# Softmax's front in two SBUF row buffers, with a new step order and new splits of the first input and the last output

## The chip, the cores and the metric

The kernel runs on one core of one Trainium2 chip. The metric is device time in microseconds. Five engines matter: TensorE (PE; weight loads are listed as PEld), VectorE (DVE), ScalarE (ACT), GpSimd (POOL) and SyncE (SP), which issues the DMAs. Each runs its own queue in order; they meet through semaphores.

## The reference

A chain of four layer pairs on `x` of shape [32, 32, 128], each adding to `x`. The change touches the start and the end of the third pair and its long middle:

```python
x = x + L0_ffn(L0_cond(x))
x = x + L1_ffn(L1_cond(x))          # top-2 of 8 experts
x = x + L2_ffn(L2_cond(x))          # L2_cond: 8 gated experts + a shared one
x = x + L3_ffn(L3_cond(x))          # top-2 of 8 experts

def attn_layer(x, Wqkv, qs, ksc, Wo):            # in L2_ffn, 16 heads of 64
    q, k, v = split(x @ Wqkv)                     # by heads
    q = l2norm(q) * qs; k = l2norm(k) * ksc
    q, k = rotary(q), rotary(k)                   # q*cos + rotate_half(q)*sin, scaled
    sim = q @ k.T * 8.0, masked causally          # windows of 32 positions
    return softmax(sim) @ v @ Wo

for i in range(6):                                # DEPTH
    x = attn_layer(shift_tokens(x), ...) + x
    x = ffn_layer(shift_tokens(x), ...) + x       # layer norm, a * gelu(gate) @ W2
```

`l2norm` divides by the norm, bounded from below by 1e-12.

## The kernel before

**Tiling.** The 1024 tokens are kept transposed, 128 features on the partitions, in two halves of 512 columns (`half(buf, j)`). Products that need full precision are split into a high and a low part, and one product is three matmuls. Helpers carry the records: `mm` (L351) every matmul, `activate` (L806) most of ScalarE, `tt` (L1045) and `stt` (L1048) most of VectorE's products, `tt` (L1467) GpSimd's.

**The stages.** The mixing of the second pair is `top2(r1)`. The gated layer runs from about 285 to 445 us in 18 groups (9 experts by two halves). The transformer runs from about 449 us, six layers of 16 steps: a step is one pair of heads in one half, so eight steps are a half (of a layer). Layer 0's first half has no feed-forward beside it; from then on the feed-forward of the half before is spread over the steps of the next half. The layers 1 to 5 are a hardware loop. After the last step a drain of five steps finishes the last pairs, then the last feed-forward, L3_cond and `top2(r3)` follow.

**A step.** Work on a pair of heads is staggered over the steps by `LAGS`: at step k, projection, squares, norms and turn belong to pair k, `front` to pair k-2, exponents and sums to pair k-3, and so on. In the first four steps of a half (`s < TH`), two value products per step stand in the queue as well; the next five carry what `PE_AT`, `ACT_AT` and `DVE_AT` put there, as (step, slot): attention's output, layer norm's centre and variance, gates, ups, down.

The queues in a step, before:
- TensorE: project (6 matmuls), slots 0 and 1, weighted (16 matmuls of `w,region_a`, prob times value), slot 2, scores (64 small ones), slot 3, norms (32 small ones).
- ScalarE: feed-forward, exponents, mask (writes the causal bias into the score banks 4 and 5 with an activate of `const`), squares, values, inverse norms, logs, values, gather.
- VectorE: turned, sums, feed-forward, turn (rotary product and lane shuffle of q and k), feed-forward, `front`, feed-forward.
- GpSimd: shares (probability times reciprocal), then for each of q and k a product and an addition (rotate).

**`front`** (L1311) takes the scores of one pair, four operations on 128x256 after a transpose of the query norms: bound the scores by the inverse key norm (`stt`), multiply by the query factor (`tt`), reduce to minus the maximum, add it (`tt`) into `srow`, which the exponent on ScalarE reads. The first three work in place in the score banks of PSUM. The mask of the next pair, and TensorE's next scores, wait for the fourth (`a_sub`):

```python
stt(s, inv[:, k % 4, :, 0:TH * SEQ], 1.0 / L2_EPS, s, ALU.min, ALU.mult).then_inc(S["a_sm"], 1)
```

**The edges.** At the gated layer VectorE makes the high and low part of `x` and the gated inputs of the first expert, GpSimd the low parts of these; then VectorE splits the second expert's weights (`gated_split(1)`). At the transformer's start VectorE clears `pbd`, fills the shifted columns and splits `y` into high and low parts. Behind the last step `attention_out(l, 1, 0, HP)` multiplies all eight head pairs of the second half with `Wo`.

Of the kernel before, what the change touches and what calls it, by code (L numbers as in the profile page):

```python
# [7 lines left out]
ALU = mybir.AluOpType  # L8
# [38 lines left out]
LAGS = dict(mask=2, logs=1, inverse=2, scores=2, front=2, exps=3, sums=3, shares=3, turned=4, weighted=5, gather=5)  # L47
WEIGHTED_AT = 2
PE_AT = dict(out=((3, 3), (4, 1), (4, 3), (4, 3)), centre=(5, 0), var=(5, 3), gates=((6, 2), (6, 3), (6, 3)), ups=((6, 3), (7, 0), (7, 3)), down=(7, 3))
ACT_AT = dict(square=(5, 4), scale=(6, 2), gates=(7, 0), high=(7, 5), v=(12, 5), qk0=(13, 5), qk1=(2, 5))  # L50
DVE_AT = dict(attended=(5, 0), apply=(5, 4), ups=((6, 4), (7, 2), (7, 2)), out=(7, 4))
# [37 lines left out]
def program(nc, x_d, ids_d, types_d, const_d, small_d, w0_d, k16_d, k8_d, ew_d, l1_d, gw_d, l2_d, l3_d, out_d):  # L89
    with ExitStack() as ctx:  # L90
# [53 lines left out]
        srow, prob, probn, probt = (sb(n, UN * SEQ) for n in ("srow", "prob", "probn", "probt"))  # L144
        pbd = w0[:, 0:2 * UN * P]
# [203 lines left out]
        def _(pe):  # L349
# [352 lines left out]

            def between(l, k, slot):
                if k >= STEPS:
                    return
# [27 lines left out]
            def layer(l, first=0, end=STEPS):  # L733
                for k in range(first, end):
                    if k < STEPS:
                        project(l, k)
                    between(l, k, 0)
                    between(l, k, 1)
# [5 lines left out]
                    between(l, k, 2)  # L744
                    if live(l, k, "scores"):
                        scores(*of(l, k, "scores"))
                    between(l, k, 3)
                    if k < STEPS:
                        norms(l, k)
# [11 lines left out]
            attention_out(l, 1, 0, HP)  # L761
# [42 lines left out]
        def _(act):  # L804
# [62 lines left out]
            top2(r1)  # L867

# [13 lines left out]
            high(GU * FC - 1)  # L882
            for j in range(NH):
                act.wait_ge(S["c2_out"], j + 1)
                activate(half(v, j), bank(6 + j), ACT.Copy).then_inc(S["c2_v"], 1)

# [7 lines left out]
            def exponents(l, k):  # L894
                act.wait_ge(S["a_sub"], l * STEPS + (k + 1))
                if after(l, k, 1):
                    act.wait_ge(S["a_pn"], l * STEPS + k)
                activate(prob[:, :], srow[:, :], ACT.Exp).then_inc(S["a_p"], 1)

            def mask(l, k):  # L900
                if after(l, k, 1):
                    act.wait_ge(S["a_sub"], l * STEPS + k)
                else:
                    act.wait_ge(S["a_bits"], 1)
                activate(ps[:, 4 * HALF:6 * HALF].rearrange("p (h n) -> p h n", h=2)[:, :, 0:TH * SEQ],
                         part(const, CONST, "causal").unsqueeze(1).to_broadcast([P, 2, TH * SEQ]), ACT.Copy)\
                    .then_inc(S["a_mk"], 1)
# [75 lines left out]
            def steps(l, first, end):  # L983
                for k in range(first, end):
                    feed_forward(l, k, 0)
                    feed_forward(l, k, 1)
                    feed_forward(l, k, 2)
                    feed_forward(l, k, 3)
                    if live(l, k, "exps"):
                        exponents(*of(l, k, "exps"))  # L990
                    if live(l, k, "mask"):
                        mask(*of(l, k, "mask"))
                    if k < STEPS:
                        squares(l, k)
                    if k < STEPS and k % HP < TH:
                        values(l, k // HP, 2 * (k % HP))
                    if live(l, k, "inverse"):
                        inverse_norms(*of(l, k, "inverse"))
                    if live(l, k, "logs"):
                        norm_logs(*of(l, k, "logs"))  # L1000
                    feed_forward(l, k, 4)
                    if k < STEPS and k % HP < TH:
                        values(l, k // HP, 2 * (k % HP) + 1)
# [4 lines left out]
            nc.scalar.preload_act_table_set("natural_log_exp_and_others")  # L1008
# [34 lines left out]
        def _(dve):  # L1043
# [139 lines left out]
            def top2(r):  # L1183
# [43 lines left out]
                for g in range(FIRST_BY_DVE - 1, NH * E):  # L1227
# [13 lines left out]
            top2(r1)  # L1241

            def gated_in(e):
                if e >= 2:
                    dve.wait_ge(S["c2_u"], (e - 1) * NH * FC)
                for j in range(NH):
                    if e == 0:
                        dve.wait_ge(R1["add"], (E - 1) * NH + j + 1)
                        nc.vector.tensor_copy(half(x_high, j), half(x_res, j)).then_inc(S["c2_xh"], 1)
                        dve.wait_ge(S["c2_xh"], j + 1)  # L1250
                        tt(half(x_low, j), half(x_res, j), half(x_high, j), ALU.subtract).then_inc(S["c2_xl"], 1)
                    gate = gate_c[:, e * ROWS + j * HR:e * ROWS + (j + 1) * HR]
                    tt(by_row(half(xgs[:, e % 2, :], j)), by_row(half(x_res, j)), per_row(gate), ALU.mult)\
                        .then_inc(S["xg_whole"], 1)
                    dve.wait_ge(S["xg_whole"], XG_MIXED + e * NH + j + 1)
                    nc.vector.tensor_copy(half(xg_high[:, e % 2, :], j), half(xgs[:, e % 2, :], j)).then_inc(S["xg_high"], 1)

            gated_in(0)
            gated_in(1)
            gated_split(1)  # L1260
            for n, at in SPLITS.items():
                if at >= SPLIT_AT:
                    dve.wait_ge(S["in_w" + n], 16)
                    a, b = l2_parts["w" + n]
                    nc.vector.tensor_copy(w_high[:, a:b], l2w[:, a:b]).then_inc(S["split_h"], 1)
            for g in range(GU):
                e, j = divmod(g, NH)
                for c in range(FC):
# [11 lines left out]
            def split_shifted(l, j):  # L1280
                high, low = half(xs_high, j), half(xs_low, j)
                if isinstance(l, int) and l == 0:
                    nc.vector.tensor_copy(high[0:DH, :], half(v, j)[0:DH, :]).then_inc(S["a_xh"], 1)
# [27 lines left out]
            def front(l, k):  # L1311
# [6 lines left out]
                units = s.rearrange("p h (t k) -> p h t k", k=SEQ)  # L1318
                stt(s, inv[:, k % 4, :, 0:TH * SEQ], 1.0 / L2_EPS, s, ALU.min, ALU.mult).then_inc(S["a_sm"], 1)
# [78 lines left out]
            def steps(l, first, end):  # L1398
                if first == 0:
                    cosines(l)  # L1400
                for k in range(first, end):
                    if live(l, k, "turned"):
                        turned(*of(l, k, "turned"))
                    if live(l, k, "sums"):
                        sums(*of(l, k, "sums"))
                    feed_forward(l, k, 0)
                    feed_forward(l, k, 1)
                    if k < STEPS:
                        turn(l, k)
                    feed_forward(l, k, 2)  # L1410
# [5 lines left out]
            link(nc.vector.memset(pbd, 0.0))  # L1416
            dve.wait_ge(S["c2_v"], 1)
# [5 lines left out]
            link(nc.vector.memset(by_row(xs[DH:P, :])[:, :, 0:1], 0.0))  # L1423
# [41 lines left out]
        def _(pool):  # L1465
# [99 lines left out]
            for n, at in SPLITS.items():  # L1565
                if at >= SPLIT_AT:
                    split_weights(0, n)
# [129 lines left out]
```

## Time and profile before

| what | value |
| --- | --- |
| median of 3 runs | 1306.22 us (1303.14 to 1308.14) |
| profiled execution | 1304.98 us, its span 1303.2 us, mean granted clock 0.962 |
| PE / DVE / ACT / POOL busy | 92% / 74% / 54% / 64% of the span |
| steady stretch of the transformer | 498 to 1161 us |

A row of the timeline gives start and duration in us, engine, line, operation, output<-inputs by tile name, shapes, and in brackets the idle time just ahead of it with what ended it. In a table by windows each engine has busy us and, in brackets, its instructions; PEclk is the share of full speed that TensorE was granted.

### The profile page before, as it was taken

What the parts mean: (1) busy time and instruction counts of PE and PEld (TensorE: products, weight loads), DVE (VectorE), ACT (ScalarE), POOL (GpSimd) and SP (SyncE); (2) the same over time, 40 slices, a digit from 0 to 9 for tenths busy, and PEclk for the clock granted to TensorE, in tenths of its full rate; (3) what the DMA queues carried; (4) which work ended last, traced back from release to release, by engine and by line L of the source; (5) the groups of instructions that cost most, each with busy time, mean ns of one, the idle gap of its engine ahead of it and who ended that gap; (6) DMA issues with size and microseconds to landing.
All of it is one profiled execution on the core that took longest, in us unless ns stands there. A gap on an engine that the chain in (4) does not pass through costs nothing.

```text
span 1303.2 us, 35701 instructions
## 1 busy us (share of the span) xinstructions
PE 1203.4 (92%) x14162; PEld 800.6 (61%) x14162; DVE 958.7 (74%) x1979; ACT 702.5 (54%) x1317; POOL 833.2 (64%) x690
## 2 busy tenths in 40 slices
PE   8899999978999888999989998999899989996687
PEld 4586758767787656565646565656556555653465
DVE  2583458876777678797888887888788887882476
ACT  1002058854555456765656666666566756661475
POOL 0243433246888799887778687878787878760043
PEclk9897999989999989999999999999999999997799
DMA  8001000030110001211211221122112211101000
GB/s 353 1 1 49 25 1 1 1 147 26 49 49 25 1 10 26 49 38 34 58 31 37 44 63 31 23 52 53 35 31 45 51 36 34 40 15 17 1 1 17
DMA packets 111842, 52.14 MB, mean 40 GB/s; under 512 B 105528, under 2 KB 105656, under 8 KB 111056
## 3 DMA queue, kind: packets, MB, share of 16 engines
q1 hardware_dynamic: 111696, 49.97, 14.4%
q8 instruction: 120, 1.97, 0.6%
q14 instruction: 26, 0.21, 0.1%
HBM read 36.83 MB, written 0.52 MB: 29 GB/s over the span
## 4 chain that ended last, share of the span: by engine, by line
PE 71%; DVE 9%; issue 7%; ACT 6%; POOL 5%; DMA 1%; SPq 0%; POOLq 0%; ACTq 0%; DVEq 0%
PE ps L351 71%; ACT scratch L806 3%; POOL x_res L1467 2%; ACT region_h L806 1%; POOL ghid_low L1467 1%; DVE scratch L1045 1%; DVE srow L1045 1%; POOL scratch L1467 1%; DVE ps L1045 1%; DVE smax L1325 1%; DVE y L1048 1%; DVE ps L1048 1%; POOL region_h L1467 0%; DMA w<-in_w 0%; ACT norm L806 0%
## 5 line engine op out<-in xcount | busy, mean ns | idle before, releaser
L806 ACT ACTIVATE scratch<-ps 128x512 f32<-128x512 f32 x310 | 176.4, 593 | 190.8 <-PE ps L351 169.9
L1467 POOL TENSOR_TENSOR ghid_low<-region_h,ghid_high 128x512 fp32r<-128x512 f32 x94 | 129.8, 1409 | 121.7 <-ACT ghid_high L806 120.4
L1467 POOL TENSOR_TENSOR scratch<-scratch,trig 128x512 f32<-128x512 f32 x96 | 123.0, 1281 | 42.9 <-DVE scratch L1309 42.9
L806 ACT ACTIVATE region_h<-ps 128x512 f32<-128x512 f32 x144 | 85.5, 596 | 117.4 <-PE ps L351 115.6
L1467 POOL TENSOR_TENSOR swp_odd<-swp_odd,trig 128x512 f32<-128x512 f32 x96 | 123.0, 1281 | 39.6 <-DVE swp_odd L1309 39.1
L1467 POOL TENSOR_TENSOR x_res<-x_res,scratch 128x512 f32<-128x512 f32 x48 | 64.8, 1354 | 120.5 <-DVE scratch L1048 88.4
L351 PEld LDWEIGHTS ps<-w,region_a 128*64 128x64 f32 x1536 | 85.2, 140 | 57.8 <-issue 56.6
L351 PE MATMUL ps<-w,region_a 128*64 128x128 f32 x1536 | 109.0, 285 | 10.2 <-DMA w<-probt 9.1
L351 PE MATMUL ps<-xs_high,w_high 128*128 128x512 f32 x192 | 89.5, 466 | 22.5 <-issue 13.8
L806 ACT ACTIVATE ghid_high<-region_h 128x512 fp32r<-128x512 f32 x168 | 101.7, 627 | 0.0
L351 PE MATMUL ps<-scratch,const 128*32 128x64 f32 (+1 forms) x3096 | 92.6, 256 | 7.9 <-DVE scratch L1309 5.0
L1467 POOL TENSOR_TENSOR xg_low<-scratch,xg_high 128x512 fp32r<-128x512 f32 x34 | 51.8, 1532 | 72.1 <-DVE xg_high L1129 68.0
L351 PE MATMUL ps<-region_h,l2w 128*128 128x512 f32 x192 | 93.2, 621 | 1.2 <-ACT region_h L806 0.8
L1467 POOL TENSOR_TENSOR probn<-prob,srec 128x256 f32<-128x256 f32 x96 | 59.2, 617 | 53.5 <-DVE srec L1338 53.5
L806 ACT ACTIVATE prob<-srow 128x256 f32<-128x256 f32 x97 | 40.1, 414 | 94.8 <-DVE srow L1045 94.7
L351 PEld LDWEIGHTS ps<-scratch,const 128*32 128x32 f32 (+1 forms) x3096 | 49.1, 107 | 64.7 <-issue 42.1
L351 PE MATMUL ps<-scratch,l2w 128*128 128x512 f32 x144 | 77.0, 636 | 5.9 <-ACT scratch L806 3.6
L1045 DVE TENSOR_TENSOR ghid_low<-region_h,ghid_high 128x512 fp32r<-128x512 f32 x82 | 56.1, 723 | 32.6 <-ACT ghid_high L806 32.6
L351 PE MATMUL ps<-xs_high,w_low 128*128 128x512 f32 x192 | 79.4, 414 | 0.0
L351 PE MATMUL ps<-xs_low,w_high 128*128 128x512 f32 x192 | 78.6, 421 | 0.0
L1045 DVE TENSOR_TENSOR region_h<-ps,trig 128x512 f32<-128x512 f32 x96 | 65.3, 680 | 12.4 <-ACT scratch L806 9.5
L1309 DVE STREAM_SHUFFLE swp_odd<-ps 128x512 f32<-128x512 f32 x96 | 71.3, 742 | 0.0
(223 smaller groups left out, 3174.2 us busy)
## 6 DMA issues: line engine op xcount, KB each, us to landing
l2w<-in_l SPq DMA_DIRECT2D x24, 512.0 KB, 4.3
region_a<-in_gw SPq DMA_DIRECT2D x9, 768.0 KB, 4.3
w<-probt SPq DMA_DIRECT2D x192, 32.0 KB
w<-probt_odd SPq DMA_DIRECT2D x192, 32.0 KB, 1.9
region_b<-in_l SPq DMA_DIRECT2D x1, 4612.0 KB, 25.4
region_a<-in_ew SPq DMA_DIRECT2D x2, 2048.0 KB, 12.7
l2w<-in_l SPq DMA_DIRECT2D x6, 576.0 KB, 5.0
region_b<-in_l SPq DMA_DIRECT2D x1, 2068.0 KB, 7.8
```

The costliest lines, as they stand in the source:

```text
L351: return nc.tensor.matmul(out, lhsT, rhs, start=start, stop=stop, **kw)
L806: return nc.scalar.activation(out, in_, func, **kw)
L1045: return nc.vector.tensor_tensor(out, a, b, op)
L1048: return nc.vector.scalar_tensor_tensor(out, a, s, b, op0, op1)
L1309: nc.vector.stream_shuffle(swp[k % 2][:, q, :], b, SWAP).then_inc(S["a_swp"], 1)
L1325: nc.vector.tensor_reduce(smax[:, :].rearrange("p (h t) -> p h t", h=2), units, AX.X, ALU.max, negate=True).then_inc(S["a_mx"], 1)
L1467: return nc.gpsimd.tensor_tensor(out, a, b, op)
```

## The change

- **`front`** writes the first operation's result into an SBUF row buffer, one of two by the pair's parity: `srow`, or a piece of `w0` (its rows read `w` in the trace). The second to fourth operation work in that buffer. The mask and `scores_ready` wait for the first operation. `front` itself now waits for the exponent of two pairs before.
- **Order of a step.** The tables have new places. TensorE has the weighted product between slots 0 and 1, the scores between 1 and 2; the odd value product moves behind the scores. ScalarE has exponents and mask behind the first feed-forward place, logs and inverse norms (now of the same pair) ahead of the value copies. VectorE has sums behind the first feed-forward place.
- **Last output.** In the drain, `attention_out` is issued in pieces of 2, 2, 1, 1, 1 head pairs, one per step; one pair is left.
- **First input.** ScalarE makes `x_high` of the gated layer; the first half's input is made between the last two `weigh` of `top2(r1)`, where the split of the second expert's weights and the memset of `pbd` now stand too. The transformer's `v` and `qk0` weights are split on VectorE in the gated layer's last two groups, low parts too (GpSimd made them before). The activation table is loaded ahead of the transformer's first copies, and ScalarE makes the unshifted half of `xs_high` in layer 0.

```diff
-WEIGHTED_AT = 2
+WEIGHTED_AT = 1
-DVE_AT = dict(attended=(5, 0), apply=(5, 4), ups=((6, 4), (7, 2), (7, 2)), out=(7, 4))
+DVE_AT = dict(attended=(5, 1), apply=(5, 4), ups=((7, 0), (7, 3), (7, 3)), out=(7, 4))
...
+        srows = srow, w0[:, 2 * UN * P:2 * UN * P + UN * SEQ]
...
                 if after(l, k, 1):
-                    pe.wait_ge(S["a_sub"], l * STEPS + k)
+                    pe.wait_ge(S["a_sm"], l * STEPS + k)
...
+            def last_output(l, k, slot):
+                if slot == 0:
+                    first = min(2 * (k - STEPS), k - STEPS + 2)
+                    if first == 0:
+                        pe.wait_ge(S["f_v2"], l * NH + 1)
+                    attention_out(l, NH - 1, first, min(2 * (k - STEPS) + 2, k - STEPS + 3))
...
-            attention_out(l, 1, 0, HP)
+            attention_out(l, 1, HP - 1, HP)
...
+            for j in range(NH):
+                act.wait_ge(R1["add"], (E - 1) * NH + j + 1)
+                activate(half(x_high, j), half(x_res, j), ACT.Copy).then_inc(S["c2_xh"], 1)
...
-                activate(prob[:, :], srow[:, :], ACT.Exp).then_inc(S["a_p"], 1)
+                activate(prob[:, :], srows[k % 2][:, :], ACT.Exp).then_inc(S["a_p"], 1)
 
             def mask(l, k):
                 if after(l, k, 1):
-                    act.wait_ge(S["a_sub"], l * STEPS + k)
+                    act.wait_ge(S["a_sm"], l * STEPS + k)
...
-                    if r is r1 and g == E:
-                        gated_split(0)
+                    if r is r1 and g in (E, E + 3):
+                        gated_split((g - E) // 3)
+                    if r is r1 and g == E + 5:
+                        link(nc.vector.memset(pbd, 0.0))
                 weigh(NH * E - 2)
+                if r is r1:
+                    gated_first(0)
                 weigh(NH * E - 1)
...
+            def first_split(n):
+                dve.wait_ge(S["in_w" + n], 16)
+                a, b = l2_parts["w" + n]
+                nc.vector.tensor_copy(w_high[:, a:b], l2w[:, a:b]).then_inc(S["split_h"], 1)
+                dve.wait_ge(S["split_h"], list(SPLITS).index(n) + 1)
+                tt(w_low[:, a:b], l2w[:, a:b], w_high[:, a:b], ALU.subtract).then_inc(S["split_" + n], 1)
...
-                units = s.rearrange("p h (t k) -> p h t k", k=SEQ)
-                stt(s, inv[:, k % 4, :, 0:TH * SEQ], 1.0 / L2_EPS, s, ALU.min, ALU.mult).then_inc(S["a_sm"], 1)
+                row = srows[k % 2][:, :].rearrange("p (h n) -> p h n", h=2)
+                units = row.rearrange("p h (t k) -> p h t k", k=SEQ)
+                if after(l, k, 2):
+                    dve.wait_ge(S["a_p"], l * STEPS + (k - 1))
+                stt(row, inv[:, k % 4, :, 0:TH * SEQ], 1.0 / L2_EPS, s, ALU.min, ALU.mult).then_inc(S["a_sm"], 1)
...
-                tt(srow[:, :].rearrange("p (h t k) -> p h t k", h=2, k=SEQ), units,
-                   smax[:, :].rearrange("p (h t) -> p h t", h=2).unsqueeze(3).to_broadcast([P, 2, TH, SEQ]), ALU.add)\
-                    .then_inc(S["a_sub"], 1)
+                tt(units, units, smax[:, :].rearrange("p (h t) -> p h t", h=2).unsqueeze(3).to_broadcast([P, 2, TH, SEQ]),
+                   ALU.add).then_inc(S["a_sub"], 1)
```

VectorE, `front` of an odd step in layer 0, before (`ps` is the score banks, `qfac` the query factor, `inv` reads `norm`):

```order
L1314 STREAM_TRANSPOSE qfac<-norm 128x128 [waits a_r]
L1048 SCALAR_TENSOR_TENSOR ps<-norm,ps 128x2x128 [waits a_s]
L1045 TENSOR_TENSOR ps<-ps,qfac 128x2x128 [waits a_qf,a_sm]
L1325 TENSOR_REDUCE smax<-ps 128x8 [waits a_sc]
L1045 TENSOR_TENSOR srow<-ps,smax 128x256 [waits a_mx]
```

The same place after:

```order
L1336 STREAM_TRANSPOSE qfac<-norm 128x128 [waits a_r]
L1062 SCALAR_TENSOR_TENSOR srow<-norm,ps 128x256 [waits a_p,a_s]
L1059 TENSOR_TENSOR srow<-srow,qfac 128x256 [waits a_qf,a_sm]
L1350 TENSOR_REDUCE smax<-srow 128x8 [waits a_sc]
L1059 TENSOR_TENSOR srow<-srow,smax 128x256 [waits a_mx]
```

Only the first operation reads PSUM now; the second and the fourth have two SBUF inputs, and nothing moved past them.

ScalarE, the head of a step in the loop after, ahead of the squares (`scratch<-ps`; `a_sub` is the fourth operation of `front`, `a_sm` the first):

```order
L814 ACTIVATE prob<-w 128x256 [waits a_pn,a_sub]
L814 ACTIVATE ps<-const 128x2x128 [waits a_sm]
L939 REGISTER_ALU
L941 REGISTER_ALU [waits a_pr]
L814 ACTIVATE scratch<-ps 128x512 [waits a_ss]
```

The exponent of the row stands ahead of the mask, as before; the mask's own wait is now for the first operation.

TensorE, the drain behind the last step, before (`region_h,l2w` is attention times `Wo`, `w,region_a` probability times value):

```order
L351 MATMUL ps<-w,region_a 64x128 x8
L351 MATMUL ps<-region_h 32x32 x32
L351 MATMUL ps<-w,region_a 64x128 x8
L351 MATMUL ps<-k_inv 32x32 x32
L351 MATMUL ps<-w,region_a 64x128 x24
L351 MATMUL ps<-region_h,l2w 128x512 x8
L351 MATMUL ps<-u,const 128x512
```

The same place after:

```order
L352 MATMUL ps<-region_h,l2w 128x512 x2
L352 MATMUL ps<-w,region_a 64x128 x8
L352 MATMUL ps<-region_h 32x32 x32
L352 MATMUL ps<-region_h,l2w 128x512 x2
L352 MATMUL ps<-w,region_a 64x128 x8
L352 MATMUL ps<-k_inv 32x32 x32
L352 MATMUL ps<-region_h,l2w 128x512
L352 MATMUL ps<-w,region_a 64x128 x8
L352 MATMUL ps<-region_h,l2w 128x512
L352 MATMUL ps<-w,region_a 64x128 x8
L352 MATMUL ps<-region_h,l2w 128x512
L352 MATMUL ps<-w,region_a 64x128 x8
```

The eight products with `Wo` stood in one block behind the last weighted products; now seven stand between these, and one behind (the trace counts two records for each of them).

## Rows read from the trace of the kernel before

**Rows 1.** The page, part 1: busy us, share of the span, instructions.
```profile
PE 1203.4 (92%) x14162; PEld 800.6 (61%) x14162; DVE 958.7 (74%) x1979; ACT 702.5 (54%) x1317; POOL 833.2 (64%) x690
```

**Rows 2.** Busy time by windows: us, PE PEld DVE ACT POOL, clock, DMA, GB/s.
```profile
692.07:697.83 5.76, 5.71 (x126) 4.01 (x126) 5.36 (x14) 4.24 (x10) 5.25 (x6) 1.00 0.15 26
277.00:300.00 23.00, 12.81 (x39) 9.67 (x40) 18.48 (x22) 4.94 (x8) 12.39 (x9) 0.78 0.53 209
440.00:457.00 17.00, 11.25 (x70) 7.44 (x68) 14.65 (x20) 5.94 (x10) 11.29 (x10) 0.90 0.00 0
457.00:498.00 41.00, 32.28 (x717) 22.80 (x718) 32.74 (x85) 23.56 (x48) 39.18 (x34) 0.92 0.09 15
498.00:1161.00 663.00, 638.76 (x10983) 391.75 (x10986) 547.78 (x1351) 421.40 (x816) 532.04 (x464) 0.98 0.19 40
1161.00:1203.00 42.00, 29.65 (x384) 17.55 (x384) 18.30 (x43) 11.14 (x22) 8.59 (x9) 0.80 0.10 17
```

**Rows 3.** Timeline of one value step, all engines, 691.9 to 698.6 us.
```profile
691.92 1.09 PE L351 MATMUL ps<-w,region_a 128*64 128x128 f32 x16
692.07 0.69 DVE L1045 TENSOR_TENSOR region_h<-ps,trig 128x512 f32<-128x512 f32 x1
...
694.86 1.28 POOL L1467 TENSOR_TENSOR region_h<-region_h,swp_odd 128x512 f32<-128x512 f32 x1
695.21 0.43 DVE L1045 TENSOR_TENSOR ps<-ps,qfac 128x256 f32<-128x256 f32 x1
...
695.67 0.42 DVE L1325 TENSOR_REDUCE smax<-ps 128x8 f32<-128x256 f32 x1
...
696.13 0.42 DVE L1045 TENSOR_TENSOR srow<-ps,smax 128x256 f32<-128x256 f32 x1
...
696.59 0.42 ACT L806 ACTIVATE prob<-srow 128x256 f32<-128x256 f32 x1 [1.45 <-DVE srow L1045]
...
697.22 1.06 ACT L806 ACTIVATE scratch<-ps 128x512 f32<-128x512 f32 x2
...
697.83 0.69 DVE L1045 TENSOR_TENSOR region_h<-ps,trig 128x512 f32<-128x512 f32 x1
```

**Rows 4.** Timeline of VectorE and GpSimd in the gated layer.
```profile
288.95 0.68 DVE L1045 TENSOR_TENSOR scratch<-x_res,gate_c 128x512 f32<-128x512 f32 x1
...
324.68 5.88 POOL L1467 TENSOR_TENSOR ghid_low<-region_h,ghid_high 128x512 fp32r<-128x512 f32 x4
324.92 1.78 DVE L1045 TENSOR_TENSOR scratch<-x_res,gate_c 128x512 f32<-128x512 f32 x1
```

**Rows 5.** Single tiles: count, ns min/median/max, first and last start us, forms.
```profile
L1045 DVE TENSOR_TENSOR ps<-ps,qfac x96: 432/432/433, 468.3 to 1180.4; 128x256 f32<-128x256 f32 x96
...
L1045 DVE TENSOR_TENSOR lpf<-lpf,shift x6: 115/449/542, 527.6 to 1137.8; 128x6 f32<-128x6 f32 x6
```

**Rows 6.** Timeline of TensorE in layer 0's first half.
```profile
491.14 0.83 PE L351 MATMUL ps<-scratch,const 128*32 128x64 f32 x32 [1.69 <-DVE scratch L1309]
...
496.95 0.83 PE L351 MATMUL ps<-scratch,const 128*32 128x64 f32 x32 [1.68 <-DVE swp_odd L1309]
```

**Rows 7.** Timeline around the feed-forward: ScalarE's gather, TensorE at a layer's end.
```profile
722.16 0.60 ACT L806 ACTIVATE region_h<-ps 128x512 f32<-128x512 f32 x1
...
742.69 0.49 PE L351 MATMUL ps<-xs_high,w_high 128*128 128x512 f32 x1 [0.90 <-ACT xs_high L806]
```

**Rows 8.** Timeline of TensorE at the gated layer's and the transformer's entry.
```profile
285.49 0.77 PE L351 MATMUL ps<-x_high,gw_high 128*128 128x512 f32 x1 [5.41 <-POOL xg_low L1467]
...
296.52 0.80 PE L351 MATMUL ps<-x_high,gw_high 128*128 128x512 f32 x1 [4.73 <-DVE region_h L1045]
...
449.53 0.47 PE L351 MATMUL ps<-xs_high,w_high 128*128 128x512 f32 x1 [3.27 <-DVE xs_high L1284]
```

**Rows 9.** Timeline of TensorE in the drain behind the last step.
```profile
1177.09 1.97 PE L351 MATMUL ps<-w,region_a 128*64 128x128 f32 x16 [4.12 <-DMA w<-probt]
...
1191.57 10.07 PE L351 MATMUL ps<-region_h,l2w 128*128 128x512 f32 x16 [0.79 <-ACT region_h L806]
```

More of the change, by code:

```diff
@@ L46 @@
 BIAS_STEP = 10
-LAGS = dict(mask=2, logs=1, inverse=2, scores=2, front=2, exps=3, sums=3, shares=3, turned=4, weighted=5, gather=5)
-WEIGHTED_AT = 2
-PE_AT = dict(out=((3, 3), (4, 1), (4, 3), (4, 3)), centre=(5, 0), var=(5, 3), gates=((6, 2), (6, 3), (6, 3)), ups=((6, 3), (7, 0), (7, 3)), down=(7, 3))
-ACT_AT = dict(square=(5, 4), scale=(6, 2), gates=(7, 0), high=(7, 5), v=(12, 5), qk0=(13, 5), qk1=(2, 5))
-DVE_AT = dict(attended=(5, 0), apply=(5, 4), ups=((6, 4), (7, 2), (7, 2)), out=(7, 4))
+LAGS = dict(logs=1, inverse=1, scores=2, front=2, exps=3, sums=3, shares=3, turned=4, weighted=5, gather=5, mask=2)
+WEIGHTED_AT = 1
+PE_AT = dict(out=((4, 0), (4, 2), (4, 3), (4, 3)), centre=(5, 1), var=(5, 2), gates=((6, 0), (6, 2), (6, 2)), ups=((6, 3), (7, 0), (7, 2)), down=(7, 2))
+ACT_AT = dict(square=(5, 3), scale=(6, 0), gates=(6, 5), high=(7, 5), v=(12, 5), qk0=(13, 5), qk1=(2, 5))
+DVE_AT = dict(attended=(5, 1), apply=(5, 4), ups=((7, 0), (7, 3), (7, 3)), out=(7, 4))
 GU = (E + 1) * NH
@@ L743, in layer @@
                         scores_ready(l, k)
-                    between(l, k, 2)
+                    between(l, k, 1)
                     if live(l, k, "scores"):
                         scores(*of(l, k, "scores"))
+                    between(l, k, 2)
                     between(l, k, 3)
@@ L885, in _ @@
                 activate(half(v, j), bank(6 + j), ACT.Copy).then_inc(S["c2_v"], 1)
+                act.wait_ge(S["c2_out"], NH)
+                act.wait_ge(S["c2_v"], j + 1)
+                activate(half(xs_high, j)[0:DH, :], half(v, j)[0:DH, :], ACT.Copy).then_inc(S["a_xh"], 1)
             tiny, lnback, lneps = (part(const, CONST, n) for n in ("tiny", "lnback", "lneps"))
@@ L1006, in steps @@
                     feed_forward(l, k, 5)
-            nc.scalar.preload_act_table_set("natural_log_exp_and_others")
+                    if k < STEPS and k % HP < TH:
+                        values(l, k // HP, 2 * (k % HP) + 1)
             steps(0, 0, SPLIT_AT)
@@ L1235, in top2, with gated_half, gated_first @@
                     weigh(g - 2)
-                    if r is r1 and g == E:
-                        gated_split(0)
+                    if r is r1 and g in (E, E + 3):
+                        gated_split((g - E) // 3)
+                    if r is r1 and g == E + 5:
+                        link(nc.vector.memset(pbd, 0.0))
                 weigh(NH * E - 2)
+                if r is r1:
+                    gated_first(0)
                 weigh(NH * E - 1)
-            top2(r1)
+            def gated_half(e, j):
+                gate = gate_c[:, e * ROWS + j * HR:e * ROWS + (j + 1) * HR]
+                tt(by_row(half(xgs[:, e % 2, :], j)), by_row(half(x_res, j)), per_row(gate), ALU.mult)\
+                    .then_inc(S["xg_whole"], 1)
+                dve.wait_ge(S["xg_whole"], XG_MIXED + e * NH + j + 1)
+                nc.vector.tensor_copy(half(xg_high[:, e % 2, :], j), half(xgs[:, e % 2, :], j)).then_inc(S["xg_high"], 1)
+            def gated_first(j):
+                dve.wait_ge(R1["add"], (E - 1) * NH + j + 1)
+                gated_half(0, j)
+                dve.wait_ge(S["c2_xh"], j + 1)
+                tt(half(x_low, j), half(x_res, j), half(x_high, j), ALU.subtract).then_inc(S["c2_xl"], 1)
             def gated_in(e):
@@ L1246, in gated_in @@
                 for j in range(NH):
[L1247 to L1258, printed above, removed]
-            gated_in(1)
[L1260 to L1265, printed above, removed]
+                    gated_half(e, j)
+            def first_split(n):
[4 more added lines that the diff above has]
+                tt(w_low[:, a:b], l2w[:, a:b], w_high[:, a:b], ALU.subtract).then_inc(S["split_" + n], 1)
+            top2(r1)
+            gated_first(1)
+            gated_in(1)
             for g in range(GU):
                 e, j = divmod(g, NH)
+                if g in (GU - 2, GU - 1):
+                    first_split(("v", "qk0")[g - GU + 2])
                 for c in range(FC):
@@ L1414, in steps @@
                     feed_forward(l, k, 4)
-            link(nc.vector.memset(pbd, 0.0))
-            dve.wait_ge(S["c2_v"], 1)
+            dve.wait_ge(S["c2_out"], NH)
             for part_xs in (xs_high, xs_low):
@@ L1422, in _ @@
                 split_shifted(0, j)
-            link(nc.vector.memset(by_row(xs[DH:P, :])[:, :, 0:1], 0.0))
+            nc.vector.memset(by_row(xs[DH:P, :])[:, :, 0:1], 0.0)
             steps(0, 0, SPLIT_AT)
```

29 lines of the change are left out of this document (11 added, 18 removed).

## Prediction

> **What bounds the kernel now.** I read the page first: TensorE is busy 92% of the span and carries most of the chain that ended last [rows 1], so time can be gained only where TensorE stands still, and lost wherever an engine that feeds it falls behind. The table by stage says where it stands still [rows 2]. In the transformer's steady stretch, 498 to 1161 us, TensorE is busy 638.76 of 663 us at clock 0.98; little is to be had there. It is idle at three edges: the entry to the gated layer (12.81 of 23 us busy, clock 0.78), the transformer's first steps (32.28 of 41 us) and the drain behind the last step (29.65 of 42 us, clock 0.80).
>
> The average hides how narrow the margin is inside the steady stretch. A half-layer has eight steps; four carry the value projections ("value steps"), four the feed-forward. In a value step VectorE and ScalarE form a closed loop [rows 3]: `front` ends with `srow` (696.13 + 0.42 = 696.55), ScalarE's exponent starts at 696.59, then come the mask and, at 697.22, the squares, whose first half lets VectorE begin the next `turn` at 697.83; `turn` leads into the next `front`. From turn to turn (692.07 to 697.83) is 5.76 us, nothing in the ring waits for TensorE, and TensorE is busy 5.71 of the same 5.76 us [rows 2]. Both limits coincide: a longer ring is paid at once. In layer 0's first half, where there is no feed-forward to fill the steps, TensorE already waits for the ring: its norm products come 5.81 us apart with 1.7 us of waiting for the shuffled rows [rows 6]. In the four feed-forward steps TensorE is the longer one and hides a slower ring.
>
> **Part 1: `front` in SBUF rows.** Before, the second and fourth operation read one operand from PSUM. Now both read two operands from SBUF. The question is whether such an operation waits for GpSimd, which is at work nearly all through a value step (5.25 of 5.76 us, [rows 2]). The transformer has almost no such VectorE operation before, so the price comes from elsewhere. In the gated layer a 128x512 product of two SBUF tiles takes 0.68 us where GpSimd is idle, and 1.78 us (324.92 to 326.70) where it starts inside a GpSimd group of four that takes 1.47 us each (5.88 / 4): it ends 0.55 us behind the first of the four [rows 4]. It has thus done 0.13 us of its work before GpSimd's operation is over and the rest after. The one small case inside the transformer, `lpf<-lpf,shift`, runs 0.115 us once and 0.45 to 0.54 us otherwise, while `ps<-ps,qfac`, with its PSUM operand, takes 432 to 433 ns in all 96 cases, GpSimd at work or not [rows 5].
>
> The Trainium skill, SBUF — State Buffer, section Who interferes with whom, says that a VectorE instruction with two SBUF inputs contends with a GpSimd instruction that reads SBUF, the loser standing still for the other's whole instruction, and that one with at most one SBUF input does not. The trace agrees: 1.78 against 0.68 us, and 0.43 us flat with PSUM. It speaks against this part of the change.
>
> What it costs in a value step, counted from the turn's start T = 692.07 in [rows 3]. The second operation would come at T + 3.14 (695.21), inside GpSimd's addition of T + 2.79 to 4.07 (694.86 + 1.28). It ends 0.42 - 0.13 = 0.29 behind it, at 4.36. The maximum takes 0.42 and 0.04 of issue, so the fourth arrives at about 4.86. GpSimd's next product then runs, until 5.35 if VectorE's remainder doesn't hold it up and until 5.64 if it does in full; I take 5.50. The fourth ends 0.29 later, at 5.79, where it ends at 4.48 now (696.55). So +1.31 us on the ring, 5.76 to 7.07. The bounds are 0 (both operations fall between GpSimd's) and 2 x 1.28 = 2.56 (each waits a whole GpSimd operation). Between ends so far apart I take the value worked out from the phase, which is nearest to the 1.10 us that the contended row lost.
>
> How often it is paid. Of the eight steps of a half, the ring is the limit in three intervals (between the four value steps); 11 halves follow layer 0's first one: 33 x 1.31 = +43.2. In layer 0's first half it is in six: +7.9. The feed-forward steps are long enough to hide it: `lpf<-lpf,shift` comes once a layer, from 527.6 to 1137.8 us six times [rows 5], so a half takes 610.2 / 10 = 61.0 us and four of its steps 61.0 - 4 x 5.76 = 38.0, 9.5 each, against a ring of 7.07.
>
> What does the early release of the PSUM banks give? Mask and scores now wait for `front`'s first operation and not for its fourth. But on ScalarE the exponent of the same row stands ahead of the mask, and the exponent waits for the fourth: it started 0.04 us behind `srow`, the mask right behind it [rows 3]. So the mask is not earlier, nor are the scores, which need it. `front`'s new wait, for the exponent of two units before, is over a ring earlier and holds up nothing behind it on VectorE. I take 0; the most it could give is the 1.34 us from 695.21 to 696.55 per interval.
>
> **Part 2: the order in a step.** Same work in other places. In the five steps with layer norm and gates, ScalarE's square of the centred rows now stands behind the squares of the step, and the gather (0.60 us, [rows 7]) that frees region_h stands behind it; the variance product and the third gate product on TensorE come before the work that used to cover that. I price the variance at 0.5, the first gate at 0.1 and the third at 0.5 us: 1.1 us per half, by one ScalarE operation of 0.6 us each for the two, x 11 = +12.1. The bounds are 0 and 3 x 0.6 = 1.8 per half. The later `ups` on VectorE put the layer's end later: TensorE already waits 0.90 us there for the new xs_high [rows 7]; +0.5 at six boundaries = +3.0 (0 to 6).
>
> **Part 3: entries.** At the gated entry TensorE waits 5.41 us for GpSimd's xg_low and then 4.73 us for VectorE's region_h [rows 8]. With the x copies on ScalarE and the second expert's split inside top2, the second wait goes: -4.73. The first keeps most of its length, since GpSimd's xg_low is now queued behind the last addition of the mixing: -0.44. The second wait was followed by some 3.4 us at half clock (the stretch has 0.78, [rows 2]), so -1.7. The added VectorE work inside top2 costs +0.5 (0 to 2: one split of the weights beside the second expert's); the weight splits of the transformer that go from GpSimd to VectorE lie in the gated layer's last groups, where TensorE has products to do until 445 us and waits for neither, so 0. At the transformer's entry TensorE waits 3.27 us for xs_high [rows 8]; preloaded table, memset moved away and the lower half on ScalarE take -2.6 of it, and the half clock behind it (0.90 over 17 us means 3.4 us at half speed, [rows 2]) another 1.7: -4.3.
>
> **Part 4: the last output.** Behind the last step the 16 products of attention_out take 10.07 us alone, at 0.63 each [rows 9]. In pieces, seven of eight head pairs go into the drain's waits for the transposed rows (4.12 us before the first, [rows 9]); one pair, 2 x 0.63 = 1.26, is left: -8.8. TensorE busier in the drain may be granted the full clock; the `w,region_a` group of 16 takes 1.97 us here and 1.09 us at full speed [rows 3, 9]. I take one such group: -0.9.
>
> **Sum**, against the profiled run's 1304.98 us: +43.2 + 7.9 + 12.1 + 3.0 + 0.5 - 4.73 - 0.44 - 1.7 - 4.3 - 8.8 - 0.9 = +45.8, so 1351 us. The profiled run lies 1.24 us below the median of three, within their spread, and I leave it so.
>
> **Rivals.**
> (a) *Only one of the two operations waits*, because the other falls between GpSimd's, so that an interval pays what the second operation alone loses, 4.36 - (3.14 + 0.43) = 0.79: 39 x (1.31 - 0.79) = 20 less, 1331 us. For it: the phase is known to 0.1 us only, and GpSimd has 0.5 us free per step.
> (b) *The clock falls too.* A ring of 7.07 us leaves TensorE idle 1.3 us in each value step; the three stretches with the longest waits have clocks of 0.78, 0.80 and 0.90, the steady one 0.98 [rows 2]. If each half then had one stretch as long as the 3.4 us taken above for the gated entry, 12 x 1.7 = 20: 1371 us. Against it: layer 0's first steps, with 1.7 us waits per step, still have 0.92.
> (c) *No port wait, the order costs as priced*: the sum without 51.1 is -5.3, 1300 us, within 0.5%.
> (d) The other side: *no port wait, and the new order is free*, as TensorE has other work for the moved products: only the edges count, -20.4: 1285 us, faster. Its mechanism is that a product whose result goes back over one of its inputs, as in `front`'s row, keeps its 0.43 us beside GpSimd's rotations, so that the ring stays at 5.76 us in every value step. It decides at 20.4 / 39 = 0.52 us per interval: below that the change gains, above it loses. Against it stand the rows of [rows 4, 5].
> (e) *The change doesn't do what it says* is in the forecast: the banks are released early and nobody uses it. If the mask could use it, 39 x 1.34 = 52 less than (c): 1247 us; ScalarE's order rules it out.
>
> **How the numbers follow.** Forecast 0.55, (a) 0.15, (b) 0.12, (c) 0.06, (d) 0.08, (e) 0.02, and 0.02 for something slower still. A measurement of this kernel tells about 0.5%, 6.5 us, from no change. Faster: (d), (e) = 0.10; same: (c) = 0.06; slower 0.84. The range takes in (a) and (b), and at its lower end (a) without the order's cost, 1331 - 15.1 = 1316; at its upper end (b) with the order's upper bound, 11 x 0.7 = 7.7 more, 1379. It leaves out (c), (d), (e).
>
> **What would show it.** In the profile after, the row product `srow<-srow,qfac` and the sum `srow<-srow,smax` would have a mean well above 0.43 us, each ending just behind a GpSimd operation, and turns in value steps would be near 7.1 us apart; TensorE would wait for shuffled rows or ScalarE's output in value steps. If these rows stay at 0.43 us, the step that failed is the port wait and (c) or (d) holds. If they are long but turns stay 5.8 us apart, the ring had cover that I did not see. If the turns are earlier than 5.76 us, (e). The gated entry should lose its second wait, the drain its 10 us block. The largest unknown is the phase between `front` and GpSimd's four rotations.

## The result and the profile after

The changed kernel takes 1354.62 us (median of 4 runs, 1349.41 to 1358.71) against 1305.46 us; the ratio is 1.0369 (95% interval 1.0339 to 1.0399). The forecast was 1351 us. The profiled execution spans 1353.6 us, 50.4 more than before. Two executions among those of the experiments took more than twice as long as the rest of their kernel (2777.95 and 2780.5 us) and are in no ratio and no median below.

The page after, its part 1 and the chain of work that ended last:

```profile
PE 1208.6 (89%) x14162; PEld 805.3 (59%) x14162; DVE 1059.9 (78%) x1977; ACT 712.3 (53%) x1321; POOL 853.0 (63%) x688
...
PE 49%; DVE 22%; issue 15%; ACT 8%; POOL 5%; DMA 1%; DVEq 0%; ACTq 0%; SPq 0%; POOLq 0%
```

TensorE has the same work as in [rows 1], VectorE is busy 101 us longer with two instructions fewer. The chain, 71% on TensorE before, is 49% on TensorE and 22% on VectorE.

The operations that grew, by tile (`w` is the second row buffer; each view gives count, shortest, median and longest in ns):

```profile
L1059 DVE TENSOR_TENSOR srow<-srow,smax x49: 424/924/953, 456.9 to 1275.0; 128x256 f32<-128x256 f32 x49
...
L1059 DVE TENSOR_TENSOR srow<-srow,qfac x48: 425/1229/1541, 455.2 to 1233.2; 128x256 f32<-128x256 f32 x48
...
L1059 DVE TENSOR_TENSOR w<-w,qfac x48: 425/1150/1258, 462.3 to 1237.3; 128x256 f32<-128x256 f32 x48
...
L1059 DVE TENSOR_TENSOR w<-w,smax x48: 425/940/955, 463.9 to 1238.3; 128x256 f32<-128x256 f32 x48
```

The shortest of each takes 424 or 425 ns, about what the row product always took before (432 ns in [rows 5]); the median is 0.92 to 1.23 us. One value step shows how, VectorE first, then GpSimd, then ScalarE (timeline):

```profile
575.31 0.69 DVE L1059 TENSOR_TENSOR region_h<-ps,trig 128x512 f32<-128x512 f32 x1
...
578.41 1.24 DVE L1059 TENSOR_TENSOR srow<-srow,qfac 128x256 f32<-128x256 f32 x1
...
580.14 0.95 DVE L1059 TENSOR_TENSOR srow<-srow,smax 128x256 f32<-128x256 f32 x1
...
582.03 0.20 DVE L1362 RECIPROCAL srec<-sden 128x8 f32<-128x8 f32 x1
582.37 0.69 DVE L1059 TENSOR_TENSOR k_inv<-ps,trig 128x512 f32<-128x512 f32 x1
...
578.09 1.28 POOL L1490 TENSOR_TENSOR region_h<-region_h,scratch 128x512 f32<-128x512 f32 x1
579.33 1.48 POOL L1490 TENSOR_TENSOR scratch<-scratch,trig 128x512 f32<-128x512 f32 x1
...
581.13 0.42 ACT L814 ACTIVATE prob<-srow 128x256 f32<-128x256 f32 x1 [1.84 <-DVE srow L1059]
581.45 0.37 ACT L814 ACTIVATE ps<-const 128x256 f32<-128x256 f32 x1
581.76 1.06 ACT L814 ACTIVATE scratch<-ps 128x512 f32<-128x512 f32 x2
```

The row product comes inside GpSimd's addition, which ends at 579.37, and ends 0.28 us behind it, at 579.65; the row sum comes inside GpSimd's next product, which ends at 580.81, and ends 0.28 behind that. The turn starts 7.06 us after the last (5.76 in [rows 3]). The mask starts behind the exponent, as the order of ScalarE says.

The stages after, in the columns of [rows 2] (the first is a value step):

```profile
577.42:584.48 7.06, 5.71 (x125) 4.06 (x125) 6.66 (x15) 5.18 (x11) 6.90 (x5) 1.00 0.13 21
...
273.00:296.00 23.00, 17.52 (x69) 13.34 (x68) 16.11 (x23) 11.42 (x19) 16.19 (x13) 0.93 0.54 209
427.00:444.00 17.00, 13.31 (x83) 9.33 (x82) 8.83 (x19) 9.40 (x16) 9.34 (x10) 0.96 0.00 0
...
498.00:1220.00 722.00, 643.54 (x10921) 398.19 (x10918) 639.03 (x1341) 426.08 (x809) 548.24 (x458) 0.97 0.17 37
```

TensorE does the same 5.71 us in a value step of 7.06; its granted clock there is 1.00, as before. The edges are better than before: the gated entry has clock 0.93 (0.78), the transformer's entry 0.96 (0.90). TensorE there and in the drain (timeline; [rows 8, 9] answer to them):

```profile
281.67 0.48 PE L352 MATMUL ps<-x_high,gw_high 128*128 128x512 f32 x1 [4.62 <-POOL xg_low L1490]
...
288.01 0.50 PE L352 MATMUL ps<-x_high,gw_high 128*128 128x512 f32 x1 [0.35 <-DVE region_h L1059]
...
436.58 0.47 PE L352 MATMUL ps<-xs_high,w_high 128*128 128x512 f32 x1
...
1248.70 1.12 PE L352 MATMUL ps<-region_h,l2w 128*128 128x512 f32 x2 [0.70 <-ACT region_h L814]
```

By the start of `front`'s transpose (`qfac<-norm`), the span splits in three, in us: to the first one 467.3 us before and 454.5 after (-12.8); from the first to the 96th 709.1 and 781.1 (+71.9); behind it 126.8 and 118.0 (-8.8).

### The profile page after: what moved, and what is told of

The parts are those of the page before. It is cut to its first block, busy times and chain, and to the rows that moved or that the text cites. A ratio compares the mean times of both kernels' runs of the same rounds, so it can differ in the third digit from the quotient of the medians.

```text
span 1353.6 us, 35798 instructions
## 1 busy us (share of the span) xinstructions
PE 1208.6 (89%) x14162; PEld 805.3 (59%) x14162; DVE 1059.9 (78%) x1977; ACT 712.3 (53%) x1321; POOL 853.0 (63%) x688
## 3 DMA queue, kind: packets, MB, share of 16 engines
q8 instruction: 120, 1.97, 0.6%
## 4 chain that ended last, share of the span: by engine, by line
PE 49%; DVE 22%; issue 15%; ACT 8%; POOL 5%; DMA 1%; DVEq 0%; ACTq 0%; SPq 0%; POOLq 0%
PE ps L352 49%; DVE w L1059 4%; DVE srow L1059 4%; POOL x_res L1490 3%; ACT scratch L814 3%; DVE smax L1350 2%; DVE scratch L1331 2%; POOL ghid_low L1490 1%; DVE region_h L1059 1%; DVE swp_odd L1331 1%; DVE scratch L1059 1%; ACT L961 1%; ACT ps L814 1%; DVE qfac L1336 1%; DVE w L1062 1%
## 5 line engine op out<-in xcount | busy, mean ns | idle before, releaser
L1490 POOL TENSOR_TENSOR swp_odd<-swp_odd,trig 128x512 f32<-128x512 f32 x96 | 129.2, 1346 | 53.0 <-DVE swp_odd L1331 53.0
L1490 POOL TENSOR_TENSOR scratch<-scratch,trig 128x512 f32<-128x512 f32 x96 | 131.2, 1366 | 46.5 <-DVE scratch L1331 46.5
L352 PE MATMUL ps<-xs_high,w_high 128*128 128x512 f32 x192 | 92.5, 482 | 23.1 <-issue 14.3
L352 PE MATMUL ps<-region_h,l2w 128*128 128x512 f32 x192 | 89.7, 606 | 2.9 <-ACT region_h L814 2.1
L352 PE MATMUL ps<-w_high,xs_high 128*128 128x512 f32 x96 | 44.5, 464 | 39.2 <-ACT region_a L814 39.1
L814 ACT ACTIVATE prob<-srow 128x256 f32<-128x256 f32 x49 | 20.5, 418 | 102.7 <-DVE srow L1059 102.5
## 6 DMA issues: line engine op xcount, KB each, us to landing
region_a<-in_ew SPq DMA_DIRECT2D x2, 2048.0 KB, 12.8
```

The costliest lines, as they stand in the source:

```text
L352: return nc.tensor.matmul(out, lhsT, rhs, start=start, stop=stop, **kw)
L814: return nc.scalar.activation(out, in_, func, **kw)
L1490: return nc.gpsimd.tensor_tensor(out, a, b, op)
```

## Experiments

Theory P: the loss is the wait of `front`'s two operations with two SBUF inputs for GpSimd. Rival O: the loss is the new step order. Ratios are to the kernel before, run on the same chip beside them; 0.1% is 1.3 us. Differences of two ratios are uncertain by 0.4 to 0.7%.

**Front back in PSUM.** The changed kernel with the lines of the row buffer undone:

```diff
-                stt(row, inv[:, k % 4, :, 0:TH * SEQ], 1.0 / L2_EPS, s, ALU.min, ALU.mult).then_inc(S["a_sm"], 1)
+                stt(s, inv[:, k % 4, :, 0:TH * SEQ], 1.0 / L2_EPS, s, ALU.min, ALU.mult).then_inc(S["a_sm"], 1)
...
-                    act.wait_ge(S["a_sm"], l * STEPS + k)
+                    act.wait_ge(S["a_sub"], l * STEPS + k)
```

> The changed kernel with front back in the score banks of PSUM, as before; new step order, entries and last output kept. Theory P (each of front's two operations with two SBUF inputs waits for GpSimd): the value steps fall back from 7.05 to about 5.8 us, 33 x 1.28 + 8.9 = 51 us go, about 1304 us. Rival O (the new step order makes the loss, the port wait only fills idle time): still over 1340 us, value steps at 7 us.

Measured: 1304.35 us, ratio 0.9987 (0.9957 to 1.0016). The row product in PSUM, by tile:

```profile
L1059 DVE TENSOR_TENSOR ps<-ps,qfac x96: 431/432/433, 454.9 to 1185.5; 128x256 f32<-128x256 f32 x96
```

Value steps are 5.76 us again. The whole loss goes with the row buffers; rival O falls.

**Row buffers alone.** The kernel before with those same lines changed the other way, nothing else.

> The kernel before with front's row buffers alone, and the earlier release of the banks with them. Theory P: +51 us, about 1357 us, value steps of 7.05 us from turn to turn. Rival O: within 10 us of the kernel before, 1305 to 1315 us.

Measured: 1365.26 us, ratio 1.0447 (1.0387 to 1.0507); value steps of 7.07 us. Theory P again, 7 to 8 us more than it said. This kernel also has 12.0 us of the waits at the loop's back edge that the tests below come upon; there 11 to 12 us of such waits are worth 4 to 6 us.

**Order of before.** The changed kernel with the tables and step orders of before.

> The changed kernel with the step order (all places and queues) of before; front in SBUF rows, entries and last output kept. Theory P: the order has cost some 71.9 - 51 = 21 us over the 12 halves, so about 1334 us. Rival O: the loss goes, about 1285 to 1295 us.

Measured: 1352.66 us, ratio 1.0359 (1.0301 to 1.0417). Both missed: by the ratios the new order costs 0.1% beside the slow ring, uncertain by 0.65%, and not 21 us. The profiled executions are 7.1 us apart between the first and the 96th `front`.

**Entries and last output alone.** Both undone, the row buffers and the order.

> The kernel before with the entries and the split last output alone. Both theories: what the spans of the two profiles show at the edges, 12.8 us up to the first front and 8.8 us behind the last, about 1284 us. If the edges gain only because a slower transformer leaves them room, less: 1290 us or more.

Measured: 1298.72 us, ratio 0.9938 (0.9912 to 0.9965). Less than expected by 13 us. Yet its first `front` comes at 453.6 us and 118.2 us lie behind the last, as in the changed kernel: the edges gain their 22 us. The layers in between, whose code for the steps is that of before, take 14.1 us longer (723.3 against 709.2). VectorE's list of waits (total us, count, longest) has this row:

```profile
DVE probt L1366 <- issue: 19.8, 5, 5.1
```

It is the first transpose of the hardware loop, once per pass; four of the five waits are 4.8 to 5.1 us long. The kernel before has the same row with 1.3 us in five, the longest 0.3. The page counts 46 packets in the last DMA queue, which brings instructions; before has 26. Two tests followed. By theory C, VectorE's code is fetched anew at the loop's back edge (the jump from its last instruction to its first), depending on where the loop lies in the program. By its rival W, the weight splits and copies that the entries moved slow the layers.

**Two memsets more in the kernel before; entries and last output alone with seven operations fewer ahead of the loop.**

```diff
+            for _ in range(2):
+                link(nc.vector.memset(allow1[:, 0:1], 0.0))
```

> The kernel before with two one-column memsets more on VectorE in its preparation, far ahead of the transformer; nothing else. Theory C (VectorE's loop is fetched anew at its back edge as soon as its code lies a few instructions later; that is what took 13 us from the entries and the last output alone): four waits of 3 to 5 us put down to issue on VectorE, at the first transpose of the loop, and about 1305.5 + 13 = 1318 us. Rival W (the moved weight splits and copies slow the layers): no such waits, 1306 us.

> The kernel with the entries and the last output alone, and the seven VectorE operations that prepare the masks of L3_cond moved from the preparation to just ahead of their use, behind the transformer. Theory C: VectorE's waits at the loop's back edge go, halves fall from 67 to 64 us, about 1298.7 - 13 = 1286 us. Rival W: stays at 1298 us.

Measured: 1307.58 us, ratio 0.9987 (0.9961 to 1.0013), no such wait over 0.3 us; and 1298.63 us, ratio 0.9901 (0.986 to 0.9943), the wait still there (10.9 us in four). Both expectations of C failed. Counting VectorE's instructions in the traces then gave a new version, C2, in which the code had been moved the wrong way: the loop must not begin too early, nor end too late.

**Ten memsets more with entries and last output alone; seven operations fewer ahead of the loop in the kernel before; the changed kernel's loop five instructions up.**

> The kernel with the entries and the last output alone, and ten one-column memsets more on VectorE ahead of the transformer. Counted in the traces, VectorE's loop in the layers stands at instructions 703 to 1065 in the kernel before and 705 to 1067 with two memsets, both without waits at the back edge; at 694, 701, 702 or ending at 1088 it has four or five such waits. Here it stands at 711 to 1073. Theory C2 (the loop must lie within some fixed stretch from 703 to between 1073 and 1087): no waits, 46 instruction packets fall to 26, halves of 64 instead of 67 us, about 1286 us. Rival W (the entries' moved work slows the layers): 1298 us, waits stay.

> The kernel before with its seven VectorE operations for the masks of L3_cond moved behind the transformer, nothing else; the loop then stands at instructions 696 to 1058. Theory C2: four waits for issue of about 3 us at the loop's first transpose, 46 packets, second halves longer by 3 us, about 1307 + 12 = 1319 us. Rival W: no such waits, 1306 us.

> The changed kernel with VectorE's loop moved five instructions up, to 705 to 1083: seven operations moved behind the transformer, two memsets more. Theory C2: the waits of 12.4 us at the back edge go, but the ring of the value steps hides most of them: 2 to 5 us less, about 1350 us. Rival W: waits and time stay.

Measured: 1289.67 us, ratio 0.9872 (0.9836 to 0.9908); 1313.68 us, ratio 1.0044 (1.0021 to 1.0068); 1351.42 us, ratio 1.0335 (1.0296 to 1.0374). All three went as C2 said in waits and packets, and rival W falls: with ten memsets the moved work stays and the layers take 709.7 us between the first and the 96th `front`, 709.2 before; and the kernel before gets the waits without any of the moved work. In time the first two are clear of the noise; the kernel before lost 6 us where 12 were expected. The third is 0.34% below the changed kernel, uncertain by 0.5%, so its gain is not shown by the time. Positions count all of VectorE's instructions in the trace, waits and branches included:

| VectorE's loop, instructions | kernel | long waits at its first transpose | packets |
| --- | --- | --- | --- |
| 703 to 1065 | before | none | 26 |
| 705 to 1067 | before, two memsets more | none | 26 |
| 711 to 1073 | edges, ten memsets more | none | 26 |
| 712 to 1074 | front back in PSUM, ten memsets more | none | 26 |
| 705 to 1083 | changed, five up | none | 27 |
| 694 to 1056 | edges, seven moved | 10.9 us in 4 | 46 |
| 696 to 1058 | before, seven moved | 10.8 us in 4 | 46 |
| 701 to 1063 | edges alone | 19.5 us in 4 | 46 |
| 702 to 1064 | front back in PSUM | 23.7 us in 4 | 46 |
| 709 to 1087 | changed, order of before | 13.6 us in 4 | 48 |
| 710 to 1088 | the changed kernel | 12.4 us in 4 | 47 |
| 711 to 1089 | row buffers alone | 12.0 us in 4 | 47 |

"Edges" are the entries and the last output. The two kernels below, with the mask moved and with the short rotation, have their loop at 710 to 1088 as well: 10.6 and 16.7 us in four, 47 packets.

The Trainium skill, Runtime: NRT & Kernel Launch, section Instruction fetch mechanics, says that a taken branch whose target is out of the small window of fetched code forces a fetch before the engine goes on. The rows agree: waits and packets come and go together.

**Mask ahead of the exponent**, in the changed kernel:

```diff
-                    if live(l, k, "exps"):
-                        exponents(*of(l, k, "exps"))
                     if live(l, k, "mask"):
                         mask(*of(l, k, "mask"))
+                    if live(l, k, "exps"):
+                        exponents(*of(l, k, "exps"))
```

> The changed kernel with the mask ahead of the exponent on ScalarE, so that the early release of the score banks can be used. If the mask's 0.37 us close the ring: 39 x 0.41 = 16 us less, 1339 us. If VectorE's sums, which end within 0.1 us of the squares in the changed kernel, close it as well: at most 39 x 0.1 = 4 us less, 1350 to 1355 us.

Measured: 1344.56 us, ratio 1.0271 (1.0235 to 1.0308): 1% better than the changed kernel, between the two expectations. Value steps are 6.83 us, 0.23 shorter and not 0.41. The end of one of them, VectorE:

```profile
590.77 0.20 DVE L1362 RECIPROCAL srec<-sden 128x8 f32<-128x8 f32 x1
590.89 0.67 DVE L1059 TENSOR_TENSOR scratch<-ps,trig 128x512 f32<-128x512 f32 x1
```

The turn now follows the reciprocal of the row sums without idle time; in the changed kernel it came 0.14 us behind it (582.37 against 582.03 + 0.20), waiting for the squares. The exponent starts 5.80 us behind the turn in the median value step, 5.81 in the changed kernel, and the row product takes 1.24 us in both: the wait for GpSimd is as before. What got shorter is the stretch from the exponent to the next turn, 1.24 us to 1.02, and VectorE's own row sums and reciprocal, which need the exponent, end it. So the early release is worth something only with this order, and of the 0.41 us VectorE's queue leaves about half: the mechanism of the second expectation, at 0.22 us and not 0.1.

**GpSimd's rotation on 64 columns** of 512, in the changed kernel. The rotation of the other columns is left out, so this kernel only serves to time the wait:

> The changed kernel with GpSimd's products and additions of the rotation on 64 of 512 columns; the rotation of the rest is left out. Front stays in its SBUF rows. Theory P (the wait is for GpSimd): the row product and the row sum fall to about 0.43 to 0.6 us, value steps to 5.8 us, about 1300 us. Rival S (the operations are slow because they read and write SBUF in place): they stay at 0.9 to 1.2 us, 1345 us or more.

Measured: 1325.66 us, ratio 1.0117 (1.008 to 1.0155), most value steps 5.9 us. The row sum and the row product, by tile:

```profile
L1059 DVE TENSOR_TENSOR srow<-srow,smax x49: 424/425/2199, 459.4 to 1259.7; 128x256 f32<-128x256 f32 x49
...
L1059 DVE TENSOR_TENSOR srow<-srow,qfac x48: 424/549/555, 458.4 to 1214.9; 128x256 f32<-128x256 f32 x48
```

Same instructions, same buffers, GpSimd's operations shorter: the medians fall from 924 and 1229 ns to 425 and 549. Rival S falls. The time stays 25 us above what P expected. In the steps where GpSimd splits weights (2.4 us in one operation, left as it was) the row sum takes 2.0 to 2.2 us: all 15 row sums over 0.5 us lie at such a split and end 0.28 us behind it. A value step there takes 7.5 us where its neighbours take 5.9. The waits at the back edge, 16.7 us, come on top.

**The order without either wait.** Front back in PSUM, ten memsets more.

> The changed kernel with front back in PSUM and ten one-column memsets more on VectorE ahead of the transformer: entries, last output and the new step order, without the port wait and without the waits at VectorE's back edge. It differs from the version with entries, last output and memsets alone (ratio 0.987) by the step order only. If the prediction's term for the order holds (15 us): about 1305 us, ratio 0.998. If the order costs what the first two kernels with front in PSUM differ by (5.6 us): about 1296 us, ratio 0.991. If it costs nothing: 1290 us, ratio 0.987.

Measured: 1299.79 us, ratio 0.9938 (0.9913 to 0.9963). Against 0.9872 the order costs 0.66%, 8.6 us (uncertain by 5.7), between the first and the second expectation.

## Why the forecast held, and which of its terms did not

With the three kernels that have no long waits at VectorE's back edge as stages, the sum can be made again: entries and last output -16.7 us (0.9872), the order +8.6 (0.9938 less 0.9872), the row buffers +51.9 (1.0335 less 0.9938), the waits at the back edge +4.4 (1.0369 less 1.0335): +48.2 us. That these add up to the whole is no test, since each is the difference to the one before; each is uncertain by 5 to 6 us. The forecast had -20.4, +15.1, +51.1 and 0. Between the starts of the first and the 96th `front` of the profiled executions the same four differences are +0.5 (the edges gain outside that stretch), +14.8, +51.7 and +4.9 us.

- **The port wait** was right in mechanism, phase and size: a ring of 7.07 us forecast, 7.06 measured; second operation late until 0.28 behind GpSimd's (0.29 forecast); 51.9 us in all (51.1). Rivals (a), (c) and (d) fall: in 92 of 96 steps the row product takes over 0.5 us, and in 94 the row sum does. The loss goes and comes with the row buffers (0.9987 without, 1.0447 with them alone), and shorter GpSimd operations shorten the wait.
- **That the feed-forward steps hide the ring** failed in part. The forecast spread 38.0 us over four steps, 9.5 each. From `front` to `front` there are five intervals beside the three of the value steps: 7.1, 9.4, 6.8, 9.9 and 8.3 us in the kernel before, and the one of 6.8 is shorter than the ring. With the row buffers alone these five take 7.1, 9.4, 7.2, 10.1 and 8.9. A half that begins a layer takes 63.9 us then, against 58.9: 5.0 more, of which 3.75 are the three value intervals (3.93 forecast). That the total still fits is luck: in the profiled executions of the changed kernel with its loop moved and of the one with front in PSUM and ten memsets, layer 0's two halves differ by 9.9 and 6.1 us (7.9 and 3.9 forecast), the halves that begin a layer by 4.4 to 4.5 (once 6.1), and the later ones that end a layer by 0.6 to 4.3. The errors offset each other.
- **The order** is not settled in its whole size: 15.1 us forecast, 8.6 by the ratios with front in PSUM, 14.8 by the profiled executions. In the four kernels that show it, the five halves that begin a layer repeat to 0.1 us, and there it costs 1.05 us each with front in PSUM (58.9 to 60.0), as the 1.1 of the forecast had it. Beside the slow ring it costs 0.5 us in the same halves (64.0 to 64.4). So in the changed kernel the steps that wait for the ring hide about half of the order's waits there; the forecast added terms which share the same slack.
- **The edges** went as forecast and a little further at the entries: the first wait 4.62 us, the second 0.35, the transformer's wait for xs_high gone, 12.8 us up to the first front (10.7 forecast); the drain 8.8 us (9.7 forecast), where the first group of 16 waits 0.54 us in place of 4.12 and takes 1.09 in place of 1.97. Of these 21.6 us the whole kernel keeps 16.7 by the ratio (12.0 to 21.4 by its interval).
- **The waits at VectorE's back edge** were in no step. The changed kernel has four (12.4 us), worth 4.4 us of its time by the ratios and 4.9 by the profiled executions; by the time alone that is not clear of the noise.
- **That the early release gives nothing** held for the order of ScalarE in the changed kernel, as the mask experiment shows by the 1% it gains.
- **Rival (b)**: the clock's share in the steady stretch is 0.97, against 0.98. TensorE idles 1.35 us in each value step; the granted clock of the value step shown is 1.00. The 1371 us of (b) were not reached.

The cause and the size of the longer ring were forecast; that the whole comes within 4 us of the measured time is luck in part. By the profiled executions of the two kernels a half that begins a layer loses 5.5 us where three ring intervals and the order's 1.1 give 5.0, layer 0's first half 8.9 where 7.9 were forecast, the others 4.0 to 7.4, the entries give back 2.1 us more and the drain 0.9 less, and the waits at the back edge are in no term.

The best version measured is neither of the two: front in PSUM, the order of before, entries and last output as changed, and ten memsets ahead of the loop: 1289.67 us, ratio 0.9872, 5% faster than the changed kernel and 1.3% faster than the kernel before.

## What to carry to other kernels

Moving an operation's operand from PSUM to SBUF frees a bank, but a VectorE operation with both inputs in SBUF can then wait for GpSimd, as it did here in 92 to 94 of 96 steps. Price it by the phase between the two, in the loop where it lies, and ask who could use the freed bank at all. A mean over steps does not say which steps hide a longer ring; take the shortest. Where a kernel has a long hardware loop, compare instruction packets and waits for "issue" before a gain or loss is put down to an edit elsewhere.

## What was not expected of the hardware

Where VectorE's loop of 363 instructions begins at 702 or earlier, it waits 2.7 to 6.2 us at each passage of its back edge (23.7 us in four, where it begins at 702); where it begins at 703 to 712, it does not. The loop of 379 waits 2.5 to 4.3 us where it ends at 1087 or later, and does not where it lies at 705 to 1083. All the kernels here fit a stretch that begins at 703 and ends between 1083 and 1086; why there, no run shows. TensorE too waits 3.4 to 4.1 us for "issue" once per pass, in the kernel before as in the changed one; no run here took that away. GpSimd is held up as well: the product that VectorE's row product overlaps took 1.48 us in place of 1.28.
